# Neighbour stage of a small hybrid network: squares and products of one padded image, sums over channels and ranks taken on TensorE

## What was changed

The image is padded once, as 18 rows of 18 (`yp`), and its squares likewise (`sqp`). The product of a pixel with its neighbour at (dy, dx) is the product of that neighbour with its neighbour at (-dy, -dx), so four products (`pd`, DVE, before anything is turned) serve eight neighbours. PE sums squares and products over channels with `slide`, a stationary operand of 32 columns cut from a wider constant so that the four image sums fall on the wanted row; squares and products are the moving operand with 256 columns, and the rows go to the column groups 1 to 3 of the array (`tile_position`). The Laplacian of the channel mean becomes five such products in group 0. The 128x256 result in bank 4 is copied by ACT (`sums`) and turned by two transposes. The comparisons are written in bf16, and PE adds them up against +identity and -identity in PSUM (`rank_ps`), with the start value 8-k and minus the counts added by PE as well; DVE compares with 0.5 in one instruction. The dummy products of the stage are gone. The compact shifted copies `y3` are now made by ACT, the group norm uses the variance already known, `taps_high(3)`, `taps_low(1)` to `(3)` and `taps_late` stand at other places in ACT's order, and SP moves the high halves of the taps before the low ones.

```diff
-C2 = dict(lap=NH * N, lower=KN * KN, rankoff=NE + 2, pair=128, causal=128)
+C2 = dict(lapc=C, lapn=C, slide=2 * C - B, rank9=NH * KN * B, counts=NH * NH * KN * B, rankoff=NE + 2, pair=128,
+          causal=128)
...
 SP
             sp.wait_ge(s("taps_low"), 4)
-            for r in range(PH):
-                if r == 1:
+            for part_rows, parts in ((range(1), (0, 1)), (range(1, PH), (0,)), (range(1, PH), (1,))):
+                if part_rows[0]:
                     sp.wait_ge(s("filled"), filled["gtap"])
-                    sp.wait_ge(s("taps_late"), 2)
+                    sp.wait_ge(s("taps_late"), parts[0] + 1)
...
 POOL
-            g.memset(ge[:, :, :, :], 0.0).then_inc(s("filled"), 1)
...
+            pool.wait_ge(s("cnt"), 2)
+            g.tensor_scalar(cnt_bf[:, :], cnt[:, :], -MAGIC, None, ALU.add).then_inc(s("cnt"), 1)
...
 DVE
+            for n, (dy, dx) in enumerate(around):
+                rows = slice(1 - dy, 1 + HW)
+                lo, hi = (1, HW + 2) if dx < 0 else (1 - dx, 1 + HW)
+                v.tensor_tensor(pd[:, n, rows, lo:hi], yp[:, rows, lo:hi],
+                                yp[:, 1:1 + HW + dy, lo + dx:hi + dx], ALU.mult).then_inc(s("prod"), 1)
...
-            small(v.tensor_tensor(gd[:, :, :, :], ge[:, :, :, :], ge[:, :, :, :].rearrange("p j k g -> p k j g"),
-                                  ALU.subtract))
...
-            small(v.tensor_reduce(rank[:, :, :], gd[:, :, :, :].rearrange("p j k g -> p k g j"), AX, ALU.add))
...
             for d in range(1, KN):
+                v.tensor_tensor(ge[:, d - 1, :, 0:(KN - d) * B], near[:, :, 0:(KN - d) * B], near[:, :, d * B:KN * B],
+                                ALU.is_ge).then_inc(s("ge"), 1)
             dve.wait_ge(s("simexp"), 1)
+            dve.wait_ge(s("rank_ps"), 1)
+            small(v.scalar_tensor_tensor(out=wts[:, :, :], in0=rank_ps, scalar=0.5, in1=wts[:, :, :],
+                                         op0=ALU.is_le, op1=ALU.mult))
...
 PE
+            tap_rest(2)
             pe.wait_ge(s("y_pad"), 1)
+            pe.wait_ge(s("in_c"), landed["in_c"])
+
+            def laplace(n):
+
+                dy, dx = ((0, 0), (0, 1), (0, -1), (1, 0), (-1, 0))[n]
+                rows, cols = slice(max(0, -dy), HW - max(0, dy)), slice(max(0, -dx), HW - max(0, dx))
+                src = yp[:, 1 + rows.start + dy:1 + rows.stop + dy, 1 + cols.start + dx:1 + cols.stop + dx]
+                dst = ps[0:C, 4, 0:N].rearrange("p (r c) -> p r c", c=HW)[:, rows, cols]
+                mm = t.matmul(dst, lapc if n == 0 else lapn, src, start=(n == 0), stop=(n == 4), tile_position=(0, 0),
+                              skip_group_check=True)
+                if n == 4:
+                    mm.then_inc(s("lap_ps"), 1)
+
+            def channel_sum(n, k, src):
+
+                q, j = 1 + k // 3, 3 * n + k % 3
+                return t.matmul(ps[C * q:C * q + C, 4, 0:N], slide[:, C - B - B * j:2 * C - B - B * j], src,
+                                start=(n == 0 and k % 3 == 0), stop=(n == 1), tile_position=(0, C * q),
+                                skip_group_check=True)
+
+            laplace(0)
+            laplace(1)
+            pe.wait_ge(s("ysq"), 1)
+            for j in range(3):
+                for q in range(3):
+                    dy, dx = nbr[3 * q + j]
+                    channel_sum(0, 3 * q + j, shifted(sqp, dy, dx))
+                laplace(j + 2)
+            channel_sum(1, 4, shifted(sqp, 0, 0))
+            for n, (dy, dx) in enumerate(around):
+                pe.wait_ge(s("prod"), n + 1)
+                k = 3 * (dy + 1) + dx + 1
+                channel_sum(1, k, shifted(pd[:, n, :, :], 0, 0))
+                mm = channel_sum(1, 8 - k, shifted(pd[:, n, :, :], -dy, -dx))
+            mm.then_inc(s("sums_ps"), 1)
+            tap_rest(3)
...
+            t.matmul(rank_ps, ident_bf[:, :], rank9_bf[:, :], start=True, stop=False, skip_group_check=True)
+            for d in range(1, KN):
+                pe.wait_ge(s("ge"), d)
+                pairs = ge[:, d - 1, :, 0:(KN - d) * B]
+                t.matmul(rank_ps[:, :, d * B:KN * B], ident_bf[:, :], pairs, start=False, stop=False, skip_group_check=True)
+                t.matmul(rank_ps[:, :, 0:(KN - d) * B], ident_bn[:, :], pairs, start=False, stop=False,
+                         skip_group_check=True)
+            pe.wait_ge(s("cnt"), 3)
+            for h in range(NH):
+                mm = t.matmul(rank_ps, cnt_bf[:, 128 * h:128 * h + 128], counts_bf[:, h, :], start=False, stop=(h == 1),
+                              skip_group_check=True)
+            mm.then_inc(s("rank_ps"), 1)
+            pe.wait_ge(s("taps_low"), 4)
+            for i in pt_order[6:8]:
+                neighbour(i)
...
-            for k, (dy, dx) in enumerate(nbr):
-                for h in range(NH):
-                    mm = t.matmul(n2_ps[:, k, h, :], shifted(sq3, dy, dx, h), bo, start=True, stop=True)
...
-            keep_clock(12, 5)
```

More of the change, by code:

```diff
@@ L139, in build @@
         rs = sb("rs", [P, 2])
+        yp = sb("yp", [P, PAD, PAD])
+        sqp = sb("sqp", [P, PAD, PAD])
         y3 = sb("y3", [P, 3, PAD, HW])
[L141 to L146, removed]
+        pd = sb("pd", [P, 4, PAD, PAD])
+        sums = sb("sums", [P, N])
+        prod = sb("prod", [P, 6, NH, P])
+        gme = sb("gme", [P, 1])
         gmu = sb("gmu", [P, 8])
         gy = sb("gy", [P, N])
-        av = sb("av", [P, NH, B])
         absd = sb("absd", [B, N])
@@ L152, in build @@
         cnt = sb("cnt", [B, N])
[L153 to L163, removed]
+        n2 = sb("n2", [P, NH, KN * B])
+        rn = sb("rn", [P, NH, KN * B])
+        nt = sb("nt", [P, NH, KN * B])
+        near = sb("near", [P, NH, KN * B])
+        sim = sb("sim", [P, NH, KN * B])
+        ge = sb("ge", [P, KN - 1, NH, (KN - 1) * B], BF16)
+        wts = sb("wts", [P, NH, KN * B])
+        wsum = sb("wsum", [P, NH, B])
         wprod = sb("wprod", [P, KN, NH, P])
@@ L460, in _ @@
             taps_high(2)
+            act.wait_ge(s("y_pad"), 3)
+            a.activation(sqp[:, :, :], yp[:, :, :], ACT.Square).then_inc(s("ysq"), 1)
+            for dx in range(3):
+                a.activation(y3[:, dx, :, :], yp[:, :, dx:dx + HW], ACT.Copy).then_inc(s("y3"), 1)
             taps_low(0)
+            act.wait_ge(s("lap_ps"), 1)
+            a.activation(absd[:, :], ps[0:B, 4, 0:N], ACT.Abs).then_inc(s("absd"), 1)
+            act.wait_ge(s("sums_ps"), 1)
+            a.activation(sums[:, :], bank(4, 0, N), ACT.Copy).then_inc(s("sums"), 1)
@@ L462, in _ @@
             taps_high(3)
-            act.wait_ge(s("ptc_ps"), 1)
-            a.activation(ptc[:, :, :].rearrange("p h n -> p (h n)"), bank(5, 0, N), ACT.Copy).then_inc(s("ptc"), 1)
+            act.wait_ge(s("n2"), 1)
+            step(a.activation(flat(nt), flat(n2), ACT.Ln, scale=float(2 ** 40)))
+            a.activation(flat(rn), flat(nt), ACT.Exp, scale=-0.5, bias=wl[:, 29:30]).then_inc(s("rn0"), 1)
             taps_low(1)
             taps_low(2)
+            act.wait_ge(s("sim"), 1)
+            a.activation(flat(wts), flat(sim), ACT.Exp).then_inc(s("simexp"), 1)
@@ new lines, in _, with neighbour @@
+            mm.then_inc(s("turned_ps"), 1)
+            def neighbour(i):
+                dy, dx = nbr[i + (i > 3)]
+                for h in range(NH):
+                    mm = t.transpose(pt[:, i, h, :], compact(dy, dx, h), ident)
+                mm.then_inc(s("pt_ps"), 1)
+            pe.wait_ge(s("y3"), 3)
+            for i in pt_order[0:6]:
+                neighbour(i)
+            pe.wait_ge(s("taps_low"), 2)
+            for h in range(NH):
+                mm = t.transpose(ptc[:, h, :], compact(0, 0, h), ident)
```

241 lines of the change are left out of this document (95 added, 146 removed).

## The program it belongs to

```
counts  = 1 + round(7 * normalised |laplacian(mean over channels of x)|)     zero padding, per image
patches = the 9 pixels around each pixel, image padded by reflection          [B, C, 9, pixels]
sim[k]  = <x, patch_k> / (max(|x|, eps) * max(|patch_k|, eps))                sums over channels
w[k]    = exp(sim[k]) if the rank of k among the 9 < counts else 0;  w = w / sum(w)
out     = sum over k of w[k] * patch_k;   enhanced = out + group_norm(x)
return enhanced + mlp(enhanced)
```

## The kernel as it stood

| | |
|---|---|
| median of 3 runs | 138.93 us (138.78 to 139.49) |
| the profiled execution | 138.62 us |
| span of its trace, first to last instruction | 136.8 us |
| outside the span in that execution | 1.8 us |
| busy | PE 115.4, DVE 76.4, ACT 47.9, POOL 16.3 us |
| mean granted PE clock | 0.95 of 2.4 GHz |
| neighbour stage, L647 to the end of L741 | 19.60 to 42.65 us |

### Its profile

How to read it: one execution, slowest core, us unless ns; L and a number is a source line. 1 busy time by engine, 2 the same in 40 slices (tenths; PEclk the granted TensorE clock), 3 DMA queues, 4 the chain that set the end, 5 groups by cost and what they waited for, 6 DMA issues and landing times.

```text
span 136.8 us, 2366 instructions
## 1 busy us (share of the span) xinstructions
PE 115.4 (84%) x926; PEld 77.7 (57%) x926; DVE 76.4 (56%) x209; ACT 47.9 (35%) x116; POOL 16.3 (12%) x37
## 2 busy tenths in 40 slices
PE   5499899979697894998999998859998969957962
PEld 1366597774195562554999995423444725626361
DVE  1718567969983128423710004457648699566991
ACT  4138579851101136324300000487768011033001
POOL 2189400040004300000000000330000000000000
PEclk9999999995599998699999999999999999998699
DMA  4999000689999900000000000000000000000001
GB/s 112 306 375 357 12 5 0 139 201 189 184 178 178 162 4 0 0 0 0 5 0 0 5 0 0 0 0 0 5 0 5 0 2 0 5 0 0 0 0 38
DMA packets 11384, 8.44 MB, mean 62 GB/s; under 512 B 1134, under 2 KB 10606, under 8 KB 11374
## 3 DMA queue, kind: packets, MB, share of 16 engines
q1 hardware_dynamic: 11085, 8.08, 26.3%
q10 hardware_dynamic: 288, 0.22, 0.6%
HBM read 3.97 MB, written 0.13 MB: 30 GB/s over the span
## 4 chain that ended last, share of the span: by engine, by line
PE 60%; DVE 21%; ACT 11%; issue 3%; DMA 3%; ACTq 0%; DVEq 0%
PE ps L1177 13%; PE ps L1206 5%; PE ps L909 4%; PE ps L1087 3%; PE ps L1070 3%; PE ps L1283 3%; DMA w_sb<-in_w 3%; ACT pr L445 3%; DVE big L815 2%; PE ps L975 2%; PE ps L1342 2%; PE ps L1133 2%; PE ps L965 2%; PE ps L954 1%; PE ps L917 1%
## 5 line engine op out<-in xcount | busy, mean ns | idle before, releaser
L909 PE MATMUL ps<-ones_bf 128*128 128x512 bf16 x76 | 22.9, 449 | 1.3 <-POOL ones_bf L298 1.3
L1177 PE MATMUL ps<-u,big 128*128 128x256 f16 (+15 forms) x192 | 17.9, 254 | 0.6 <-ACT u L517 0.6
L1177 PEld LDWEIGHTS ps<-u,big 128*128 128x128 f16 x192 | 17.9, 200 | 0.8 <-issue 0.8
L909 PEld LDWEIGHTS ps<-ones_bf 128*128 128x128 bf16 x76 | 8.2, 114 | 10.5 <-issue 4.9
L815 DVE SCALAR_TENSOR_TENSOR big<-pT,ps 128x512 f32<-128x512 f32 x16 | 10.4, 683 | 5.9 <-ACT pT L531 5.9
L531 ACT ACTIVATE pT<-ps,wl 128x512 f32<-128x512 f32 x16 | 10.1, 691 | 1.1 <-PE ps L1247 0.7
L791 DVE TENSOR_TENSOR ys<-ps,segm 128x256 f32<-128x256 f32 x1 | 0.4, 425 | 13.9 <-PE ps L1177 13.9
L1206 PE MATMUL ps<-big,xa 128*66 128x512 f32 x16 | 7.5, 592 | 0.0
L386 ACT ACTIVATE sq<-ps 128x256 f32<-128x256 f32 x1 | 0.4, 384 | 19.8 <-PE ps L945 19.8
L359 POOL TENSOR_SCALAR xa<-xlt,col 128x128 f32<-128x128 f32 x2 | 1.2, 610 | 41.9 <-DVE xlt L579 41.9
L1087 PE MATMUL ps<-c_sb,wprod 128*128 128x128 f32 x36 | 4.3, 277 | 1.6 <-DVE wprod L736 1.6
(11 more groups left out here) (291 smaller groups left out, 215.6 us busy)
## 6 DMA issues: line engine op xcount, KB each, us to landing
big<-gtap SPq DMA_DIRECT2D x32, 128.0 KB, 3.8
w_sb<-in_w SPq DMA_DIRECT2D x1, 644.0 KB, 5.8
mstu_sb<-in_mstu SPq DMA_DIRECT2D x1, 512.0 KB, 4.0
c_sb<-in_c SPq DMA_DIRECT2D x1, 429.5 KB, 5.5
c_sb<-in_c SPq DMA_DIRECT2D x1, 384.0 KB, 6.5
c_sb<-in_c SPq DMA_DIRECT2D x1, 296.0 KB, 5.9
wmlp_sb<-in_wmlp SPq DMA_DIRECT2D x2, 128.0 KB, 5.8
dwbd_sb<-in_dwbd SPq DMA_DIRECT2D x1, 256.0 KB
```

The source lines that it names most:

```text
L909: t.matmul(bank(free), ones_bf[:, 0:P], ones_bf[:, :], start=True, stop=True)
L1177: mm = t.matmul(yv[:, :, j:NA], ftap_j[:, tap_part, j, :], u4[:, u_part, :, 0:NA - j], start=(tap_part == u_part == j == 0), stop=(u_part ...
```

## Expected

The prediction took the stage's chain of waits over PE, DVE and PE again as the bound. First `wprod` at 32.7 instead of 37.36 gave 4.65 off 138.62, 134.0; plus 0.3, rounded to 134.2; range 132.7 to 136.6.

## On the chip

Change in run time: -4.7%.

The change makes the kernel faster: ratio of the times 0.953 [0.9475, 0.9588], 132.4 us by that ratio from 138.92 (six executions of each). The median of all six executions, 133.12, would lie inside it.

The account below looks back on a forecast made before the run.

Parts of the forecast that it names:

- The sums: PE's 18 channel sums and 5 Laplacian products: nine rounds of 0.46 plus 0.15, 4.3 us, done at 25.45.
- Everything up to 20.6 stays: Opening, before the stage: the new chain was dated by the profiled execution's clock, with nothing changed up to 20.6 us.
- The start of the sums: PE after its third `tap_rest`: first Laplacian product at 21.15, with PE rather than DVE or ACT bounding this part.
- From the end of the sums to the norms: ACT's copy, PE's wait for `taps_high(3)`, then transposes: clipped norms start at 27.5 instead of 29.60, 2.1 earlier.
- Norms to `sim`: From `n` to `sim`, mostly waiting for ACT's logarithm and exponential: 2.02 before, `sim` now at 29.6.
- From there to the ranks: DVE comparisons to 30.7, then 19 bf16 rank products on PE, 0.95; `rank_ps` ready at 31.6.
- the counts: POOL's three operations beside the chain: 1.83 in all, ready at 30.5, hidden.
- The comparisons: Eight DVE comparisons, no longer waiting for `sim`: 0.95, ending at 30.7.
- the f16 row: Price source for PE's rank products: eight f16 products with 8 columns took 0.39, 0.05 each, so 0.95 for 19.
- From the ranks to `wprod`: DVE from ranks to first `wprod`: 1.09 as before, so 32.7 instead of 37.36.
- a later dip goes: Rival, chance 0.06: the clock dip at 54, over transposes, may vanish when the block moves; 0.8 less, 133.4.
- The clock rival: Rival, chance 0.2: without dummy products the clock falls over the weighted products, costing 1.7 to 3.4: 135.9 to 137.6.

Follow-up runs that it names:

- the run on the waits: Changed kernel with the fourth high tap copy moved ahead of ACT's absolute value and the extremes ahead of the clipped norms on DVE: median 132.94 us, ratio 0.9635.
- the three variants: Changed kernel with squares written group after group (135.0 us), with the tap copy and extremes moved (132.94), and with three moves and no dummy products (131.62).

## Looking back

### Why the prediction came out as it did

*The mechanism* was right in the main. PE's narrow sums and DVE's ranking left the chain, the weighted products stayed as they were, and PE did not wait for the taps at the convolution. The stage got 5.73 shorter where 4.65 was forecast.

*The step that failed is "The sums"*: nine rounds of 0.46, "one after the other in the same group". The price of a product was right (0.43 against 0.46). The count was not: nine rounds treat the groups as if they moved in step, but they do not. The five Laplacian products ran in group 0 beside the squares, and each of the other groups has six products, 2.6 us. Measured: 3.32, so 1.0 less than the 4.3 forecast, and this is nearly all of the 1.08 by which the stage did better. In turns over the groups it was 2.83. The run in group order (+0.43) shows that the overlap is not unlimited, and the run without groups shows what was at stake.

*"Everything up to 20.6 stays"* failed too, by 1.61, and not through the change: other executions of either kernel and its variants wrote the image at 18.1 to 19.6. The prediction took one execution's opening as a constant. That the time fell below the range took both: 134.2 less the 1.0 of the sums is 133.2, inside the range. How much of the 6.5 us of the first session is such luck the timed runs don't say, since most have no profile.

*The other terms*, as durations. The start of the sums came 1.53 behind the image's write (1.55). From the end of the sums to the norms 1.77 (2.05), with 0.98 of it PE's idle before the fourth `tap_rest`, as the forecast had about 1. Norms to `sim` 2.22 (2.1). From there to the ranks 2.07 (2.0), but by another way: the counts, which the forecast had ready 1.1 before the ranks and hidden. I read the row of 1.22 in the earlier trace rows as two operations; it is the first alone, and the second took 0.40 more. The timeline of POOL after:

```profile
25.82 1.30 POOL L370 TENSOR_SCALAR cnt<-absd,dstat 4x256 f32<-4x256 f32 x1 [9.90 <-DVE dstat L694]
27.20 0.40 POOL L373 TENSOR_SCALAR cnt<-cnt 4x256 f32<-4x256 f32 x1
27.68 0.91 POOL L375 TENSOR_SCALAR cnt_bf<-cnt 4x256 bf16<-4x256 f32 x1
```

Three operations took 2.78 instead of 1.83 and ended at 28.60, level with the last rank product (28.42 + 0.17). They could end so early only because they began 7.83 behind the image's write where the forecast had 9.26: one error hid the other. So they cost little here, and only moving `dstat` up, in the run on the waits, took them out of the way. The comparisons took 1.34 instead of 0.95, the ranks' products started 0.04 apart where none waited, against 0.05 from the f16 row. From the ranks to `wprod` 1.18 (1.1), products and the rest 4.80 (4.86).

*Behind the stage* the forecast kept everything. The dip moved from 54 to about 48.4 and now covers more work that PE bounds: from the first of the attention's last products to the dummies behind them the chain takes 2.67 (49.36 to 52.03) instead of 1.84 (56.70 to 58.54), and `enh` to the end is 0.70 longer. The rival "a later dip goes" had the right place and the wrong sign.

*The clock rival* got 0.2, and half speed over the weighted products was one of the prediction's own signs of being wrong. In three timed sets of this kernel or its twin with four more columns, 12 of 18 executions had a mean clock of 0.961 or less, and in the two profiled ones among them the half speed lay over the weighted products (+2.9 and +2.7). At 0.987 the two take 131.9 to 132.5, at 0.961 and below 134.0 to 136.1. The rival was therefore not a side case but the larger part of the executions, and that the forecast of 134.2 lies between the groups is luck, not a forecast of them. The price (1.7 to 3.4) held: 2.9 and 2.7 here, 1.6 in the three variants' profiles with products at 5.93.

### What to carry to other kernels

Count column-group work per group: the length is that of the fullest group, not the number of rounds in which it is written (2.6 counted, 2.83 measured in turns, 3.32 as first written, 3.75 group after group); and write it in turns over the groups. When dummy products go, look at what PE does just ahead of the dense work behind them: a gain on another engine can come back as half speed there. Take the opening from more than one execution before it is used as a constant.

### What the runs showed of the hardware

Products of different column groups start out of the order of the code (19.53 for squares, 19.98 for an older Laplacian product). The Trainium skill (TensorE: Matmul & The Clock Gate, Part 3: Packing small matmuls — row/col tiling) says that products start and end strictly in order; this trace disagrees for the starts of products in different groups. Whether their ends leave the order too it does not tell, since ends on PE are modelled.

Some DVE instructions take about 0.2 us longer while POOL runs. The eight comparisons of the changed kernel (min/median/max ns):

```profile
L704 DVE TENSOR_TENSOR ge<-near x8: 150/198/412, 27.0 to 28.2; 128x64 bf16<-128x64 f32 x1, 128x56 bf16<-128x56 f32 x1, 128x48 bf16<-128x48 f32 x1, 128x40 bf16<-128x40 f32 x1
```

Two of POOL's three operations run beside most of them (from 27.20 and from 27.68), and they take 1.34 in all. In the run on the waits, where POOL starts at 26.08 and 26.56, it is other instructions that grow, and the comparisons take 0.93:

```profile
26.17 0.39 DVE L697 TENSOR_TENSOR nt<-nt,rn 128x72 f32<-128x72 f32 x1
26.60 0.45 DVE L698 SCALAR_TENSOR_TENSOR n<-nt,rn 128x72 f32<-128x72 f32 x1
```

In the changed kernel the first of these took 0.23, though POOL had started 0.04 before it, and the second 0.39, though POOL started nothing beside it but was 0.31 into an instruction. So POOL's running goes with the longer times, but which instructions it reaches the traces do not settle. The Trainium skill (GPSIMD Engine Reference, Specifications) says that POOL shares its SBUF interfaces with DVE and contends with DVE instructions that have two SBUF inputs; the traces agree in so far as all the longer ones shown here have two such inputs.

The kernel before gave 136.6 to 142.8 us in later sessions, at mean clocks of 0.926 to 0.963, after six executions within 0.7 us in the first. A change worth less than 2 us would need many executions here.
